# A recommender's attention pipeline: the first layer moved into the tick of the turns, setup work moved ahead of the loop, and dummy matmuls on TensorE

## What was changed

In TensorE's tick the first layer goes to the end and takes the quarter of one tick ago, that of the turns; the turns go to the front. Every later stage then takes a quarter one tick younger, on all engines, and `LAG` falls from 6 to 5. ScalarE's tanh of the first layer goes to the end of its tick. The user's product and the four turns of the permutation go from the first ticks to before the loop. `hold` issues dummy matmuls at eight places before, in the drain and after the loop. Four small additions at the end become one.

```diff
-LAG = 6
+LAG = 5
-        PACK, SPREAD = 19, (22, 20)
+        PACK, SPREAD = 18, (21, 19)
...
+        def hold(pe, bank, count):
+
+            for _ in range(count):
+                pe.matmul(bank[:, :], perm_t[:, 0, 0:P], perm_t[:, 0, :], start=True, stop=True)
...
             def tick(t):                                  # TensorE
-                z = t.ago(2)
+                z = t.ago(1)
                 if z.within:
-                    wait(pe, hist_taken, z.q + 1)
-                    wait(pe, w_row_ready, z.q + 1)
-                    for m in range(M1):
-                        wait(pe, t1_ready, M1 * (z.q - 1) + m + 1)
...
-                                             hist_t[:, z.pair, g, first:first + width], start=True, stop=True)
...
-                        last.then_inc(z1_done, 1)
-                z = t.ago(4)
+                    wait(pe, gathered[z.slot][z.a], z.arrived())
+                    wait(pe, cats_taken, z.q + 1)
+                    for k, u in enumerate(plan.tiles[z.a]):
+                        last = pe.transpose(ps_hist[:, k * P:(k + 1) * P], hist[:, z.slot, u, :], ident[:, :])
+                    last.then_inc(hist_flipped, 1)
+                z = t.ago(3)
                 if z.within:
                     wait(pe, t2_ready, z.q + 1)
...
-                z = t.ago(8)
+                z = t.ago(7)
                 if z.a == 0 and z.within:
...
-                z = t.ago(3)
+                z = t.ago(2)
                 if z.within:
                     wait(pe, t1_ready, M1 * (z.q + 1))
                     wait(pe, t2_ready, z.q)
...
-                z = t.ago(9)
+                z = t.ago(8)
...
+                z = t.ago(1)
+                if z.within:
+
+                    wait(pe, hist_taken, z.q + 1)
+                    wait(pe, w_row_ready, z.q + 1)
+                    for m in range(M1):
+                        wait(pe, t1_ready, M1 * (z.q - 1) + m + 1)
...
+                        last.then_inc(z1_done, 1)
...
             def then(t):
-                if t == 5:
-                    pe.wait_ge(user_gathered, 16 * C)
-                    pe.wait_ge(levels_ready, 1)
-                    for c in range(C):
-                        last = pe.matmul(ps_pool[0:E, :], user_tok[:, c, :], perm[:, c, :],
-                                         start=(c == 0), stop=(c == C - 1))
-                    last.then_inc(user_flipped, 1)
-                if 1 <= t <= 4:
-
-                    wait(pe, perm_taken, t - 1)
-                    for c in range(C):
-                        last = pe.transpose(ps_slots[:, c * P:(c + 1) * P], perm[:, c, (t - 1) * P:t * P], ident[:, :])
-                    last.then_inc(perm_turned, 1)
...
+            pe.wait_ge(perm_first, 1)                     # before the loop
+            pe.wait_ge(perm_rest, C - 1)
+            for a in range(4):
+                for c in range(C):
+                    last = pe.transpose(ps_z1[a // 2][a % 2][:, c * P:(c + 1) * P], perm[:, c, a * P:(a + 1) * P],
+                                        ident[:, :])
+                last.then_inc(perm_turned, 1)
...
+                pe.wait_ge(perm_taken, 4)
+                pe.wait_ge(biases_ready, 3)
+                hold(pe, ps_z2, 8)
                 pe.wait_ge(tok_ready, 1)
...
+            hold(pe, ps_hist, 7)                          # after the first MLP layer
...
+            hold(pe, ps_z1[0][0], 8)                      # after the second
...
+                hold(pe, ps_z1[0][0], (8, 3)[k])          # in the last layer
...
             def tick(t):                                  # ScalarE
-                z = t.ago(2)
+                z = t.ago(1)
                 if z.within:
+
+                    wait(act, hist_flipped, z.q + 1)
...
+                z = t.ago(2)
+                if z.within:
+                    wait(act, z2_done, z.q + 1)
...
+                z = t.ago(1)
                 if z.within:
                     wait(act, z2_done, z.q - 1)
                     for m in range(M1):
                         wait(act, z1_done, M1 * z.q + m + 1)
```

More of the change, by code:

```diff
@@ L624, in tick @@
             def tick(t):
-                z = t.ago(2)
+                z = t.ago(1)
                 if z.within:
-                    wait(pe, hist_taken, z.q + 1)
-                    wait(pe, w_row_ready, z.q + 1)
-                    for m in range(M1):
-                        wait(pe, t1_ready, M1 * (z.q - 1) + m + 1)
[L632 to L635, removed]
-                                             hist_t[:, z.pair, g, first:first + width], start=True, stop=True)
-                            at += width
-                        last.then_inc(z1_done, 1)
-                z = t.ago(4)
+                    wait(pe, gathered[z.slot][z.a], z.arrived())
[4 more added lines that the diff above has]
+                z = t.ago(3)
                 if z.within:
@@ L651, in tick @@
                     last.then_inc(scores_done, 1)
-                if isinstance(t.q, int) and t.q == quarters + 3:
+                if isinstance(t.q, int) and t.q == quarters + 2:
                     mlp1(pe, 0, (1,))
                     mlp1(pe, 1, (0,))
[L656 to L662, removed]
-                z = t.ago(8)
+                    pe.wait_ge(hist_taken, quarters)
+                    hold(pe, ps_hist, 5)
+                z = t.ago(7)
                 if z.a == 0 and z.within:
                     wait(pe, pooled_taken, z.n)
+                    if isinstance(z.n, int) and z.n == 0:
+                        pe.wait_ge(user_ready, 1)
                     wait(pe, weights_ready, z.n + 1)
@@ L696, in tick @@
                     last.then_inc(cats_done, 1)
-                if isinstance(t.q, int) and t.q == quarters + 2:
+                z = t.ago(1)
[4 more added lines that the diff above has]
+                        wait(pe, t1_ready, M1 * (z.q - 1) + m + 1)
+                        at = 0
+                        for g in range(G):
+                            first, width = plan.windows[z.a][g]
+                            last = pe.matmul(ps_z1[0][m][:, at:at + width], w_row[:, z.two, g, m * P:(m + 1) * P],
+                                             hist_t[:, z.pair, g, first:first + width], start=True, stop=True)
+                            at += width
+                        last.then_inc(z1_done, 1)
+                if isinstance(t.q, int) and t.q == quarters + 1:
                     pe.wait_ge(x0_ready, 2)
@@ L708, in tick @@
                     mlp1(pe, 3, (0, 1))
+                    hold(pe, ps_hist, 6)
             def then(t):
-                if t == 5:
-                    pe.wait_ge(user_gathered, 16 * C)
-                    pe.wait_ge(levels_ready, 1)
-                    for c in range(C):
-                        last = pe.matmul(ps_pool[0:E, :], user_tok[:, c, :], perm[:, c, :],
-                                         start=(c == 0), stop=(c == C - 1))
-                    last.then_inc(user_flipped, 1)
-                if 1 <= t <= 4:
-                    wait(pe, perm_taken, t - 1)
-                    for c in range(C):
-                        last = pe.transpose(ps_slots[:, c * P:(c + 1) * P], perm[:, c, (t - 1) * P:t * P], ident[:, :])
-                    last.then_inc(perm_turned, 1)
-                if t == 7:
-                    pe.wait_ge(user_ready, 1)
-                    pe.wait_ge(perm_taken, 4)
                 if plan.halves == 1 and t == SPREAD[1]:
@@ L750, in flip_own @@
                 last.then_inc(shared_done, 1)
+            pe.wait_ge(user_gathered, 16 * C)
+            pe.wait_ge(levels_ready, 1)
+            for c in range(C):
+                last = pe.matmul(ps_pool[0:E, :], user_tok[:, c, :], perm[:, c, :], start=(c == 0), stop=(c == C - 1))
+            last.then_inc(user_flipped, 1)
         @block.tensor
@@ L777, in _ @@
             pe.transpose(ps_soft[0:1, 0:P], excess[:, :], ident[:, :]).then_inc(most_flipped, 1)
+            pe.wait_ge(perm_first, 1)
+            pe.wait_ge(perm_rest, C - 1)
+            for a in range(4):
+                for c in range(C):
+                    last = pe.transpose(ps_z1[a // 2][a % 2][:, c * P:(c + 1) * P], perm[:, c, a * P:(a + 1) * P],
+                                        ident[:, :])
+                last.then_inc(perm_turned, 1)
             pe.wait_ge(most_ready, 1)
@@ L801, in _ @@
             with pe.Else():
+                pe.wait_ge(perm_taken, 4)
+                pe.wait_ge(biases_ready, 3)
+                hold(pe, ps_z2, 8)
                 pe.wait_ge(tok_ready, 1)
-                pe.wait_ge(perm_first, 1)
                 for kind in (1, 0):
@@ L863, in take_own @@
             act.wait_ge(setup_done, M1)
+            act.wait_ge(user_flipped, 1)
+            act.wait_ge(vec, 1)
+            act.activation(user_t[0:E, :], ps_pool[0:E, :], ACT.Copy).then_inc(user_ready, 1)
         def take_cats(act, plan, turn, bank):
@@ L887, in tick @@
             def tick(t):
```

(52 more changed lines are left out.)

## The computation

```python
# B = 512 users, T = 200 history entries, E = 64
u    = user_table[uid]
cur  = concat([mat_table[mid], cat_table[cat]])                        # 512 x 128
hist = concat([mat_table[historical_mid], cat_table[historical_cat]])  # 512 x 200 x 128
comb = concat([cur, hist, cur - hist, cur * hist])
h  = sigmoid(comb @ lau_w1 + lau_b1)      # first layer, 256 wide
h  = sigmoid(h @ lau_w2 + lau_b2)         # second layer, 128 wide
aw = h @ lau_w3 + lau_b3                  # scores
scores = softmax(where(mask == 1, aw, NEG)) * mask
lau, hmean = sum_t(scores * hist), sum_t(mask * hist) / sum_t(mask)
x = bn(concat([u, cur, lau, hmean]))
x = leaky(bn(x @ mlp_w1 + mlp_b1)); x = leaky(bn(x @ mlp_w2 + mlp_b2))
return x @ mlp_w3 + mlp_b3
```

## Baseline

| | |
|---|---|
| median of 3 runs | 838.64 us (832.75 to 839.04) |
| the profiled execution | 830.85 us, span 829.0 us |
| TensorE matmul busy | 781.4 us (94%) |
| VectorE / ScalarE busy | 629.9 us (76%) / 445.1 us (54%) |
| GpSimd busy | 583.7 us (70%) |
| chain that ended last | PE 87%, DVE 7%, issue 2%, ACT 2% |

### Its profile

One profiled execution on the slowest core, in us unless ns is written; L12 is line 12 of the kernel. 1 busy time (PEld: TensorE's weight loads), 2 busy tenths in 40 slices (PEclk: granted clock), 3 DMA queues, 4 the chain that ended last, 5 costly groups with the idle time before them and its releaser, 6 DMA issues.

```text
span 829.0 us, 20493 instructions
## 1 busy us (share of the span) xinstructions
PE 781.4 (94%) x7279; PEld 618.9 (75%) x7279; DVE 629.9 (76%) x2167; ACT 445.1 (54%) x1475; POOL 583.7 (70%) x666
## 2 busy tenths in 40 slices
PE   3469989999999999999999999999999999999985
PEld 2257767788788788788788788888788887778732
DVE  6598999866877777777877877777777877777545
ACT  5225555634655565555655555555555556666622
POOL 6577777777777777777777777777777777777300
PEclk9989999999999999999999999999999999999998
DMA  7323332223543333233333333333633333232100
GB/s 173 48 35 40 38 40 38 38 33 41 36 45 39 39 37 37 38 36 41 39 41 39 41 40 40 40 35 34 36 41 41 40 41 41 39 41 27 16 1 1
DMA packets 43930, 32.90 MB, mean 40 GB/s; under 512 B 15917, under 2 KB 33453, under 8 KB 43821
## 3 DMA queue, kind: packets, MB, share of 16 engines
q0 software_dynamic: 19072, 19.57, 25.3%
q1 hardware_dynamic: 24605, 11.53, 5.8%
q10 hardware_dynamic: 144, 0.41, 0.1%
HBM read 31.33 MB, written 0.14 MB: 38 GB/s over the span
## 4 chain that ended last, share of the span: by engine, by line
PE 87%; DVE 7%; issue 2%; ACT 2%; DMA 1%; POOL 1%; SPq 0%; DVEq 0%; ACTq 0%
PE ps_z L635 26%; PE ps_z L679 21%; PE ps_hist L692 19%; PE ps_hist L661 7%; PE ps_soft L647 5%; PE ps_pool L670 4%; PE ps_z L599 2%; PE ps_z L611 1%; DVE one_hot L1200 1%; DVE w_row L1229 1%; DMA hist<-in_L_rec_mat_table,idx_ring 1%; POOL hist L498 1%; PE ps_pool L686 1%; DMA tok_raw<-in_r_historical_cat 1%; ACT t L900 0%
## 5 line engine op out<-in xcount | busy, mean ns | idle before, releaser
L498 POOL DMA_INDIRECT hist<-in_L_rec_mat_table,idx_ring x416 | 401.0, 964 | 133.4 <-issue 126.5
L900 ACT ACTIVATE t<-ps_z,z_bias 128x102 f32<-128x102 f32 (+12 forms) x1024 | 257.6, 363 | 197.2 <-PE ps_z L635 197.2
L635 PE MATMUL ps_z<-hist_t,w_row 128*128 128x102 f32 (+12 forms) x2048 | 250.7, 275 | 2.2 <-issue 2.2
L635 PEld LDWEIGHTS ps_z<-hist_t,w_row 128*128 128x128 f32 x2048 | 238.8, 192 | 4.0 <-issue 3.7
L1200 DVE TENSOR_SCALAR one_hot<-cat_rows,cat_id 125x256 bf16<-125x256 f16 (+1 forms) x1024 | 214.9, 298 | 5.1 <-DMA cat_rows<-cat_slots 5.1
L1229 DVE SCALAR_TENSOR_TENSOR w_row<-w_raw,cur_t,ps_z 128x256 f32<-128x256 f32 x512 | 210.7, 471 | 0.0
L692 PEld LDWEIGHTS ps_hist<-cat_part,one_hot 125*128 125x128 bf16 x1984 | 168.9, 99 | 47.9 <-issue 43.7
L679 PE MATMUL ps_z<-t,w_sb 128*128 128x403 f32 (+3 forms) x512 | 203.4, 520 | 0.0
L498 POOL DMA_INDIRECT hist<-in_L_rec_cat_table,idx_ring x168 | 162.5, 967 | 51.2 <-issue 51.2
L692 PE MATMUL ps_hist<-cat_part,one_hot 125*128 125x192 bf16 x1984 | 186.1, 247 | 6.4 <-DVE one_hot L1200 3.3
L1175 DVE TENSOR_REDUCE hist<-ps_hist 128x128 f32<-128x384 f32 (+1 forms) x128 | 69.6, 544 | 115.2 <-PE ps_hist L692 114.9
(11 more groups left out here) (170 smaller groups left out, 354.8 us busy)
## 6 DMA issues: line engine op xcount, KB each, us to landing
cat_rows<-cat_slots SPq DMA_DIRECT2D x32, 250.0 KB
hist<-in_L_rec_mat_table,idx_ring POOLq DMA_INDIRECT x416, 3.4
hist<-in_L_rec_cat_table,idx_ring POOLq DMA_INDIRECT x168, 2.7
mw<-in_L_rec_mlp_w SPq DMA_DIRECT2D x1, 768.0 KB, 5.8
w_raw<-in_L_rec_lau_w SPq DMA_DIRECT2D x1, 512.0 KB, 5.5
mw<-in_L_rec_mlp_w SPq DMA_DIRECT2D x1, 512.0 KB, 6.8
tok_raw<-in_r_mask ACTq DMA_DIRECT2D x1, 400.0 KB, 3.2
tok_raw<-in_r_historical_mid SPq DMA_DIRECT2D x1, 400.0 KB, 4.1
```

The source lines that it names most:

```text
L498: pool.indirect_dma_start(dst, None, table[:, :], bass.IndirectOffsetOnAxis(idx, axis=0)).then_inc(done, 16)
L635: last = pe.matmul(ps_z1[0][m][:, at:at + width], w_row[:, z.two, g, m * P:(m + 1) * P], hist_t[:, z.pair, g, first:first + width], start= ...
L900: last = act.activation(t1[:, z.two, m, at:at + width], ps_z1[0][m][:, at:at + width], ACT.Tanh, scale=0.5, bias=z1_bias[:, m, bass.ds(z.r ...
```

## Measured

Slower: a run takes 6.9% more time than it did.

The changed kernel takes 895.36 us (893.86 to 895.94) beside 838.64 us before: a ratio of 1.0688, 95% interval 1.0647 to 1.073, so 56.7 us slower. The direction was forecast; 872 us and the range up to 885 were too low.

A forecast was written before the change was run, and what follows sets the result against it. TensorE was taken to set the loop's pace, 238.50 us of 240 busy. 838.6 us plus 46 of waits minus 9 of savings gave 875, shaded to 872 us, range 845 to 885.

The forecast's parts named there:

- The mechanism: TensorE's loop: turns and scores don't cover ScalarE's first-layer tanh before the second layer; waits in three ticks of four, 46 us.
- 0.5 us for each wait: Second layer in TensorE's loop: tanh ends at 776.30 us, TensorE ready at 775.78; near 93 x 0.5 = 46 us.
- the shading of the sum: Whole kernel: the summed 875 us lowered to 872 because the ends of matmuls are modelled.
- The savings at the ends: Before and after the loop: moved setup, dummies and shorter drain together save about 9 us.
- a shorter drain: End of the pipeline: the shorter drain may save about a microsecond more.
- The user's product and the permutation's turns: Setup: product (3.58 us) and four turns of about 0.5 us leave TensorE's full chain for idle time before first gathers.
- The dummies ahead of the spreading: Before the gathers: dummy products let the spreading (3.37 us) run at a warmer clock, saving 1 to 2 us at most.
- The last layer: After the loop: dummy products let the last layer (1.87 us) run at a warmer clock, saving 1 to 2 us at most.
- The rival in the prediction: Loop: tanh lands before turns and scores drain, no wait, only end savings, about 829 us; faster by over 1%: 0.17.

## Looking back

### Why the direction was right and the size was not

**The main cause.** Every second layer now waits for ScalarE's tanh of the same quarter's first layer, except in the tick of four in which the pooling stands between. With the second layer and all behind it put back by one tick, and the rest of the change kept, the kernel took 835.25 us instead of 895.36: 60.1 us less, more than the whole loss of 56.7 us. In the trace of the changed kernel TensorE's waits for that tanh come to 56.6 us; between 90 and 840 us they are 53.7 us, 0.62 us each in 87 cases. That it is the end of the tanh that counts was shown from the other side: one tanh call in place of four for the second half of that layer took the time to 854.83 us and the waits in the loop from 53.7 to 11.7 us, with TensorE's work unchanged.

**The mechanism was forecast.** The prediction said that turns and scores are too little work to cover the tanh, that the pooling covers it in one tick of four, and that TensorE, already full, pays for each wait. The interval between poolings shows it: in one unit of four ticks 22.68 us before, 24.70 after, 22.64 with the second layer put back.

**The step that failed: 0.5 us for each wait.** The forecast took 93 waits of 0.5 us, 46 us. From the first pooling to the last, 31 units of three ticks without pooling, the changed kernel took 767.4 us and the kernel with the second layer put back 701.2: 66.2 us more, 0.71 us for each of 93 ticks. This term was 20 us too small, and it is most of the 23.4 us by which 872 us was too low. The other 3.6 us are the shading of the sum, 838.6 + 46 - 9 = 875.6, to 872, for which the modelled ends of matmuls were the reason and no measurement.

The 0.5 came from the tick in which the tanh ended at 776.30 us and the second layer had started at 775.78. That difference is 0.52 already, and three things were left out, each small. The release takes time: in a tick of the changed kernel the tanh ended at 406.38 us and the second layer started at 406.44. The tanh there ends 3.15 us after the start of the first layer, not 3.10. And TensorE is ready a little sooner: with the second layer put back it starts 2.54 us after its neighbouring first layer (79.58 to 82.12 us), not 2.58. That gives 3.15 + 0.06 - 2.54 = 0.67 us, beside the 0.71 measured. The waits in the trace are shorter, 0.62 us, because they are counted from the modelled end of the scores; where nothing delays it, the second layer starts 0.06 us before that end (408.81 beside 408.87 us, with the second layer put back).

**The savings at the ends: 9 us came out near, by luck.** Two parts were measured. The pipeline is shorter by a tick: the first pooling comes at 90.19 us instead of 95.38 with the second layer put back, so 5.2 us, where the prediction had about a microsecond for a shorter drain. The moved setup and the dummies together, the kernel with the second layer put back against before on the same chip, gave 838.73 - 835.25 = 3.5 us. These make 8.7 us, but not where the forecast had them:

- The user's product and the permutation's turns were counted with 5.6 us, because they left a full part of TensorE's chain. They left it, but the stretch from the first turns to the first pooling stayed at 44.9 us: TensorE had 3.74 us less work in it, and VectorE was now busy for 43.41 us of it, where it had been busy for 39.68. That VectorE held it up is likely from these shares and not shown by a run.
- The dummies ahead of the spreading were counted as a gain of 1 to 2 us. In the changed kernel eight of them ran from 30.12 us for 3.55 us, when the tokens for the spreading had been ready since 28.98, and the first turns came at 50.25 us instead of 47.25. Taking them out, with the second layer put back, brought the first turns forward by 2.5 us and changed nothing at the end that the runs resolve (834.25 beside 835.25 us), since the first pooling came no sooner.
- The last layer did gain: its second part takes 0.80 us instead of 1.87. But six dummies among the products of the first MLP layer, where TensorE had worked without a break, took 1.29 us of the chain, which is more.

**The other side.** The rival in the prediction, that no wait appears and 829 us come out, fell: the waits are in the trace.

**What stays open.** Where the 3.5 us come from is not settled. The eight runs of before on that chip had a mean granted TensorE clock of 0.979 to 0.985 and took 837.99 to 840.7 us; the kernel with the second layer put back had 0.989 to 0.993 and took 832.84 to 835.98. The traced execution of before had 0.992 as well, and took 830.85 us, less than any of these. So at a like clock, as far as its record goes, the moved setup and the dummies show no gain, and the 3.5 us may be the clock alone, which the dummies may have kept up. No trace of before at the lower mean clock was kept that would show it.

TensorE may also not be the only full engine. With the second layer put back, GpSimd's gathers of table rows ran from 38.0 to 778.6 us, each 0.30 us behind the end of the one before, with no other wait after the first of them. The chain that ended last, which runs 87% through TensorE before, runs there through GpSimd:

```profile
POOL 67%; issue 22%; PE 7%; DVE 1%; ACT 1%; DMA 1%; POOLq 0%; SPq 0%; DVEq 0%
```

Without the dummies ahead of the spreading it runs 82% through TensorE again, so the two are about even. That further work taken off TensorE would then gain little is likely, and no run tested it.

### What to carry to other kernels

In a software pipeline, the work that an in-order engine does between handing a result over and needing the answer must be longer than the other engine's tail, and here it was short by about 0.7 us in three ticks of four. Making the pipeline one tick shorter took that distance away: it gave 5 us and cost 66. A wait that recurs 93 times has to be priced with care, the hand-over counted in: 0.2 us too little for each made 20 us. Before work is moved off the busiest engine in the first ticks, see which other engine is full there: VectorE was busy for 43.41 of 44.90 us, and the moved work did not shorten that stretch. Dummy matmuls belong where the engine is idle until something else ends; ahead of the spreading, and among the products of the first MLP layer, its input was already there.

### What the runs showed of the hardware

Dummies of the same shape ran at two levels. In the kernel with the second layer put back, eight took 3.57 us ahead of the spreading, 446 ns each, and eight took 1.75 us in the last layer, 219 ns each. Windows of that kernel, over the early ones, over the spreading behind them and over the first ticks (the granted clock is the third number from the end):

```profile
30.00:33.50 3.50, 3.50 (x11) 0.99 (x12) 0.00 (x0) 0.00 (x0) 0.00 (x0) 0.50 0.04 12
33.50:36.20 2.70, 2.70 (x65) 2.56 (x64) 0.36 (x1) 0.57 (x4) 0.00 (x0) 0.54 0.02 6
50.40:56.40 6.00, 5.14 (x27) 4.59 (x28) 5.97 (x19) 0.60 (x1) 4.95 (x4) 0.50 0.17 17
```

Over the early dummies the granted clock is 0.50, that is 1.2 of 2.4 GHz, after TensorE had been idle for 4.1 us, and in this run the spreading still ran mostly at that level: it took 2.82 us, in the changed kernel's own trace 1.63, before 3.35. The record of the clock can miss the lower level: in the changed kernel's trace it says 1.00 from 20 to 40 us, though the same eight dummies took 3.55 us there. The Trainium skill ("TensorE: Matmul & The Clock Gate", Wait — 56ns, not 53.3ns?) gives 426.7 ns from start to start at the lower level and 215.7 ns at the full one for 512 columns; the 446 and 219 ns measured agree within 5%.

The early dummies did not keep the lower clock away: with them it came back from 50.4 to 56.4 us, just after TensorE had waited 2.1 us for the first gathered rows, and without them it came a little later. In the kernel without them the stretch from 54 to 64 us has a granted clock of 0.57, and by its third first layer, at 67.08 us against 66.48 with the dummies, the lead of 2.5 us was gone.

```profile
54.00:64.00 10.00, 8.30 (x40) 7.44 (x41) 9.93 (x30) 3.32 (x12) 7.87 (x8) 0.57 0.21 22
```
